# Twenty-two steps of the work order at other places, from the last but one pair on

## What was changed

`program()` now sends its list through `moved`: the steps on the right of the table are taken out of their places and put directly behind the step on the left. Steps are (kind, half, unit or block, ...).

```diff
+EMPTYING = {
+    ("acc", 15, 0, 3, 1): [("ln2", 12, 0), ("x2add", 12, 0)],
+    ("hlo", 13, 0): [("mul", 15, 1, 1, 0), ("acc", 15, 1, 1, 0), ("mul", 15, 1, 1, 1), ("acc", 15, 1, 1, 1)],
+    ("z", 15, 0): [("gu", 13, 2)],
+    ("silu", 13, 8): [("gu", 13, 9)],
+    ("wdload", 14, 0): [("wdload", 14, 1)],
+    ("ln2", 13, 1): [("stat", LN2, 13, 0)],
+    ("hlo", 14, 1): [("gu", 14, 2)],
+    ("silu", 14, 2): [("op", 15, 0)],
+    ("hlo", 14, 10): [("gu", 15, 0)],
+    ("gu", 15, 1): [("gu", 15, 2)],
+    ("norm", LN2, 14): [("hlo", 15, 3)],
+    ("hlo", 15, 5): [("hmul", 15, 6)],
+    ("hhi", 15, 6): [("gu", 15, 7)],
+    ("dn", 15, 5): [("dn", 15, 6), ("gu", 15, 8)],
+    ("wdload", 15, 6): [("gu", 15, 9), ("dn", 15, 7)],
+    ("hhi", 15, 8): [("gu", 15, 10)],
+}
+
+
+def moved(steps, follows):
+
+    out, gone = [], {s for group in follows.values() for s in group}
+    for s in steps:
+        if s not in gone:
+            out += [s, *follows.get(s, ())]
+    assert len(out) == len(steps)
+    return out
...
-    return steps
+    return moved(steps, {**EMPTYING})
```

## The computation

```python
x = L0_attn_x                                   # (8, 512, 512)
x = layernorm(x + hyena(x))                     # in_proj, short conv, v*x1, long FFT convolution, *x0, out_proj
x = layernorm(x + ffn(x))
# ffn: HID = 1408
gate = silu(qlinear(x, wq_gate, s_gate))
up = qlinear(x, wq_up, s_up)
y = qlinear(gate * up, wq_down, s_down)
```

## Where the time went without the edit

| | |
|---|---|
| time, median of 3 | 1034.75 us (1033.9 to 1034.86) |
| profiled execution | 1034.23 us, its span 1032.4 us |
| PE busy | 1004.5 us, 97% |
| DVE, POOL, ACT busy | 723.4, 566.4, 426.9 us |
| granted TensorE clock | 0.993 of full speed |
| PE's share of the chain that ended last | 85% |

### Profiler output for the unedited kernel

The page is one execution under the profiler, slowest core; times in us unless marked ns, Lnnn a source line. Parts: engine busy times, 40 slices in busy tenths (PEclk is TensorE's granted clock), DMA queues, the critical chain, the costliest instruction groups (busy, mean ns, idle before and its releaser), DMA issues.

```text
span 1032.4 us, 17632 instructions
## 1 busy us (share of the span) xinstructions
PE 1004.5 (97%) x6310; PEld 816.4 (79%) x6310; DVE 723.4 (70%) x1314; ACT 426.9 (41%) x929; POOL 566.4 (55%) x628
## 2 busy tenths in 40 slices
PE   8989799999999999999999999999999999999996
PEld 5578688888888888888888888888888888888774
DVE  5677666776777777767777766776777777685544
ACT  4765434334344333533443343434334344333242
POOL 4578654664646466374646547464653746475210
PEclk9999899999999999999999999999999999999999
DMA  8665111322232322423123232323223221322332
GB/s 250 205 194 174 62 54 55 102 85 76 82 101 78 84 61 85 116 82 80 59 78 103 82 82 83 83 74 101 62 83 75 90 72 45 99 73 82 92 105 70
DMA packets 78075, 95.98 MB, mean 93 GB/s; under 512 B 32672, under 2 KB 37408, under 8 KB 77988
## 3 DMA queue, kind: packets, MB, share of 16 engines
q1 hardware_dynamic: 77490, 94.77, 31.7%
q10 hardware_dynamic: 498, 0.08, 0.0%
HBM read 77.26 MB, written 11.27 MB: 86 GB/s over the span
## 4 chain that ended last, share of the span: by engine, by line
PE 85%; DVE 5%; issue 4%; ACT 3%; POOL 2%; ACTq 0%; DMA 0%; POOLq 0%; DVEq 0%
PE gate_up L1016 13%; PE gate_up L1017 13%; PE bank L870 11%; PE bank L871 10%; PE bank L872 10%; PE down L1027 7%; PE down L1028 7%; PE bank L976 5%; PE spectrum L871 1%; PE spectrum L870 1%; PE spectrum L872 1%; PE bank L942 1%; PE bank L951 1%; POOL acc L665 1%; POOL acc L658 1%
## 5 line engine op out<-in xcount | busy, mean ns | idle before, releaser
L664 POOL TENSOR_TENSOR acc<-acc,tmp 128x256 f32<-128x256 f32 x160 | 123.7, 773 | 152.2 <-DVE tmp L777 140.9
L629 ACT ACTIVATE hid<-gate_up,gate_scale 128x256 f32<-128x256 f32 x176 | 83.1, 472 | 220.5 <-PE gate_up L1017 219.6
L777 DVE TENSOR_TENSOR tmp<-spectrum,filt 128x512 f32<-128x512 f32 x256 | 173.1, 681 | 1.2 <-POOL x L685 1.2
L1016 PE MATMUL gate_up<-x2T_hi,wg_sb 128*128 128x256 f16 x704 | 165.0, 275 | 0.0
L1017 PE MATMUL gate_up<-x2T_lo,wg_sb 128*128 128x256 f16 x704 | 163.3, 273 | 0.0
L1017 PE MATMUL gate_up<-x2T_lo,wu_sb 128*128 128x256 f16 x704 | 163.3, 273 | 0.0
L1016 PE MATMUL gate_up<-x2T_hi,wu_sb 128*128 128x256 f16 x704 | 163.3, 273 | 0.0
L658 POOL TENSOR_TENSOR acc<-acc,tmp 128x512 f32<-128x512 f32 x96 | 126.3, 1316 | 54.7 <-DVE tmp L777 54.0
L1027 PE MATMUL down<-wd_sb,hid_hi 128*128 128x512 f32 x352 | 149.1, 423 | 3.2 <-DVE hid_lo L860 2.0
L870 PE MATMUL bank<-xT_hi,win_hi 128*128 128x512 f32 x360 | 148.9, 414 | 1.6 <-POOL win_lo L647 1.0
L854 DVE SCALAR_TENSOR_TENSOR hid<-gate_up,up_scale,hid 128x256 f32<-128x256 f32 x176 | 84.5, 480 | 84.1 <-ACT hid L629 83.0
(11 more groups left out here) (159 smaller groups left out, 1906.2 us busy)
## 6 DMA issues: line engine op xcount, KB each, us to landing
wd_sb<-wd_scratch SPq DMA_DIRECT2D x176, 256.0 KB, 2.7
xstage<-in_x SPq DMA_DIRECT2D x32, 256.0 KB, 4.1
x<-in_x SPq DMA_DIRECT2D x28, 256.0 KB, 2.8
out<-x SPq DMA_DIRECT2D x28, 256.0 KB, 3.3
x<-in_win SPq DMA_DIRECT2D x12, 256.0 KB, 4.7
acc<-in_decay SPq DMA_DIRECT2D x4, 256.0 KB
x<-in_wout SPq DMA_DIRECT2D x4, 256.0 KB, 2.8
x2T_hi<-in_wu SPq DMA_DIRECT2D x4, 256.0 KB, 3.8
```

Source lines behind the costliest of these rows:

```text
L664: G.tensor_tensor(acc[:, i, 0, :], acc[:, i, 0, :], t[:, 1, :], ALU.subtract)
L777: TT(dst, spectrum[j % 2][:, :, :], k_part, ALU.mult).then_inc(made_done, 1)
L1016: mm(dst, w[:, kb, rows(q)], x2T_hi[:, kb, ts], start=kb == 0, stop=False)
```

## Forecast, written ahead of the run

TensorE was taken to bound the kernel, in the tail too, so only its standstills could be gained. Terms 1.7 + 0.9 + 1.0 + 0.4 - 0.7 = 3.3 us less gave 1031.4 us, range 1029.7 to 1033.4.

## On the chip

About level: a run takes 0.46% less time than it did.

With the change the kernel takes 1029.64 us (median of 13 runs, 1028.22 to 1033.17) against 1034.86 us for the kernel before in the same comparison. The ratio is 0.9954, 95% interval 0.9942 to 0.9965: 0.0046 x 1034.86 = 4.8 us less (by the interval 3.6 to 6.0); the two medians lie 5.2 us apart. The forecast was 1031.4 us, 3.3 us less.

A forecast was written before the change was run, and what follows sets the result against it.

The forecast's parts named there:

- The two waits for tmp: Before the first down products of pairs 14 and 15: a gate-and-up group between saves 2 x (0.6 + 0.25) = 1.7 us.
- The end: Before the last down group: two down groups instead of one fill the wait for the last hid_lo, 0.9 us more.
- The other three waits for hid_lo: TensorE's waits besides the longest: about 0.9 us, with restarts 1.65 us, of which 1.0 us was counted as gain.
- The charge for VectorE's in-order waits: VectorE waits for GpSimd's residual sum of pair 13 before hid, and a down group before hid_lo: 0.7 us lost.
- the accumulation: TensorE's one accumulation wait of 1.2 us: 0.4 us gained, as its products come a beat earlier for one step alone.
- The way to a slower time: VectorE's in-order waits delay pair 15's products; inverse transforms wait three times by 1.2 us: about 1037.5 us; slower 0.05.

## Afterwards

### Why the prediction was right, and short by 1.5 us

**What made the kernel faster.** TensorE bounds it, and in the last part it stood still at places where the next product in its own order waited for VectorE or GpSimd, while other products further down the list were ready. The change puts those in between. Between two marks of equal work, a down group ahead of every moved step and the last down group, the time fell from 132.12 to 127.22 us, 4.90 us; with TensorE's steps moved alone it fell by 4.18 us, with the steps of the other engines alone by 1.00 us. The median of 1029.64 us lies 0.06 us under the lower bound of the forecast, 1029.7; the ratio 0.9954 applied to the 1034.75 us that the forecast started from gives 1030.0 us, within it. The gain was forecast too small: 1.7 + 0.9 + 1.0 - 0.3 = 3.3 us, where the trace gives 1.66 + 0.95 + 1.65 + 0.40 us for the same terms and 0.25 us for one that was missed, 4.91 us. Below, a group (14,3) is that of half 14, unit 3.

**The two waits for tmp: right.** Forecast was that a gate-and-up group ahead of the first down products of halves 14 and 15 would save 2 x (0.6 + 0.25) = 1.7 us. Each of the two gaps cost 0.83 us, and both are gone.

**The end: right.** Two down groups instead of one beside the last silu-to-hid_lo chain were to fill 0.9 us more. With only the four table entries of the last units moved, the time between the marks fell by 0.95 us and nothing else moved.

**The other three waits for hid_lo: the term was too small.** Counted were 1.0 of 1.65 us, without saying which of the three would stay; all three went, 0.75 + 0.43 + 0.47 = 1.65 us. Down group (14,3) waited for a long hid_lo: in the kernel before it ran beside additions of GpSimd. The projection (15,0), moved ahead, gives TensorE 2.8 us of work, and this hid_lo now comes when the additions are over. VectorE's and GpSimd's rows, first of the kernel before, then of the kernel after:

```profile
964.48 1.42 DVE L860 TENSOR_TENSOR hid_lo<-hid,hid_hi 128x256 fp32r<-128x256 f32 x1 [0.48 <-ACT hid_hi L636]
...
964.36 2.68 POOL L681 TENSOR_TENSOR xstage<-xstage,out_bias 128x512 f32<-128x512 f32 x2
```

```profile
967.33 0.43 DVE L892 TENSOR_TENSOR hid_lo<-hid,hid_hi 128x256 fp32r<-128x256 f32 x1 [0.48 <-ACT hid_hi L668]
...
963.94 2.50 POOL L713 TENSOR_TENSOR xstage<-xstage,out_bias 128x512 f32<-128x512 f32 x2
```

That half 13's statistics are now done in two pieces is not needed for this: with TensorE's steps moved alone the statistics stay together, and the stretch from projection (14,0) to projection (15,1) gains 1.78 us, as against 1.79. Ahead of (14,9), hid stood on VectorE behind 1.29 us of splitting the transposed input of half 15; gate-and-up group (15,0) now lies in between. Ahead of (15,4) the move of one hid_lo behind the layer norm's shift matters: before, the shift came after that hid_lo, ScalarE's norm of 1.52 us ran from 1003.18 us, and the next silu had to wait for it. With TensorE's steps alone, where hid_lo keeps its place, that down group still stops for about 0.26 us.

**The charge for VectorE's in-order waits, 0.7 us, and the accumulation, 0.4 us gained: net -0.3 us forecast, +0.40 us measured** in the stretch of half 13's first groups. The gain was counted at a third: the accumulation wait of 1.17 us (with its group's length 1.33 us) went entirely. The charge named two waits. The one for GpSimd's residual sum of half 13 holds VectorE for 0.78 us, but costs nothing, as a projection of 2.8 us on TensorE covers it. With that projection left in its old place the kernel took 1031.22 us, and the time between the marks was 1.33 us longer, of which 0.75 us lay at the group behind this wait. The other one, for a down group ahead of a hid_lo, held VectorE for 0.24 us. New stops of about 0.9 us did come, in the groups of half 13, where VectorE is packed. The chain of waits after shows it:

```profile
921.29 1.20 DVE hid_lo L892
...
922.49 1.20 DVE stats L848 x2
...
926.03 1.36 DVE hid_lo L892
...
927.43 0.50 PE down L1059
```

There VectorE, not TensorE, makes the pace for some microseconds; the down group at 927.43 is the 0.2 us wait that is left. The 0.7 us charged comes near these 0.9, but of the two waits that it was put on, one is covered and the other took 0.24 us; that the size nearly fits is mostly luck.

**Missed altogether:** a stop of 0.25 us ahead of down group (13,7), whose gate-and-up group lasted 1.93 us where 1.68 is usual. The trace names no wait for it, and it wasn't among the terms of the sum. In the kernel after, gate-and-up group (13,9) stands ahead of it and the stop is gone; it also went with the steps of the other engines moved alone.

**The way to a slower time did not come.** It was that VectorE's in-order waits would delay the products of half 15, so that the inverse transforms wait three times by 1.2 us: about 1037.5 us. Three such waits on 1034.75 us would be 1038.4 us; as one of them is there before, two more would be 1037.2 us. In the kernel after, no inverse transform waits. Moved without TensorE's steps, the early products of half 15 delay the reading of the down banks, and a down group waits 1.4 us for it, but the inverse transforms do not wait.

### What to carry to other kernels

Where one engine is 97% busy, list its few stops with their restarts, and ask of each what ready work stands further down that engine's own list: that gives the size and the place of the gain before anything is run. Moves on two engines can be worthless or worse alone and pay together, as a wait that one makes is covered by the other: in the stretch of half 13's first groups, TensorE's moves alone lost 0.04 us, the other engines' alone lost 0.25 us, and both together gained 0.40 us. Compare such changes between marks of equal work: with the front part cut off, stretches that no edit touched agreed to about 0.01 us, while the starts of the first mark moved by more than a microsecond between single executions (889.70 to 891.80 us).

### What the runs showed of the hardware

A stop of TensorE ahead of a down group cost about 0.25 us more than the idle time that the trace names for it (0.83 for 0.59, 0.75 for 0.51, 0.47 for 0.23): the first product after it counts 0.47 to 0.50 us in the chain, 0.23 us without a stop. The rows show where the 0.25 us lie. Ahead of a down group that need not wait, the last gate-and-up product starts at 953.58 us and lasts 0.27, and the down group starts at 953.60, so the two rows overlap by 0.25 us. Ahead of a waiting one that product starts at 956.27 us and the down group at 957.13; the trace counts the idle time from the end of the product's row, 956.54, and the lost overlap comes on top.

The same hid_lo instruction takes 0.42 us by itself and 1.28 and 1.35 us beside GpSimd's additions. In the trace after, VectorE's two long ones and, behind them, GpSimd's additions at those times:

```profile
921.21 1.28 DVE L892 TENSOR_TENSOR hid_lo<-hid,hid_hi 128x256 fp32r<-128x256 f32 x1
...
926.03 1.35 DVE L892 TENSOR_TENSOR hid_lo<-hid,hid_hi 128x256 fp32r<-128x256 f32 x1
```

```profile
920.95 1.26 POOL L717 TENSOR_TENSOR x<-x,tmp 128x512 f32<-128x512 f32 x1
...
925.81 1.28 POOL L690 TENSOR_TENSOR acc<-acc,tmp 128x512 f32<-128x512 f32 x1
```

GpSimd's additions end at 922.21 and 927.09, each about 0.3 us before the hid_lo that began after them. The Trainium skill, "SBUF — State Buffer", section "Who interferes with whom", says that a VectorE instruction with two SBUF inputs contends with a GpSimd instruction that reads SBUF, that the port pair they share is an exclusive lock, and that issue order decides which of the two is blocked; both instructions here are of that kind, and the trace agrees. The hid_lo ahead of down group (14,3) fits too: it took 1.42 us in the kernel before, where it began 0.12 us behind an addition, and 0.43 us in the kernel after, where it began 0.89 us after the additions had ended. No run here took GpSimd's additions away, so that they are the cause is read from these coincidences and not shown by an experiment.
